# The choice of tokens moves from a stage of its own into the attention's stage

### What is the reference?

```python
xn = _layernorm(x, axis=-1)
x = x + attention(xn) + experts(xn)          # layer 0; layer 1 follows

def experts(xt):                              # T = 8192, E = 8, cap = T // E
    probs = softmax(xt @ Wg)
    _, top_idx = top_k(probs.T, cap)          # the cap best tokens of each expert
    sel[e, top_idx[e]] = True
    masked = where(sel, probs.T, -inf)
    tok2exp = where(sel.any(0), argmax(masked, 0), argmax(probs.T, 0))
    weights = probs[token, tok2exp]
    out = sum over e of where(tok2exp == e, weights, 0) * (gelu(xt @ W1[e]) @ W2[e])
```

### What was edited?

The functions of the choice become parts that the attention's block calls, engine by engine. VectorE makes the first two parts ahead of and behind the small operations of the position table, the third ahead of period -3, and the last two between the first periods; TensorE has the matching sums there. ScalarE, and no longer VectorE and GpSimd, clears the attention's buffers (as copies of a broadcast zero), behind the choice's exponential and ahead of the table of positions. The zero fills of the slots leave the first stage; they are issued in the attention's block from a cleared half of `kz`. Large buffers of the choice lie in buffers of the attention. Its two banks of PSUM are halves of the scores' banks. The semaphores of the choice are now cleared behind the attention's block.

```diff
-            sp.wait_ge(zero_ready, 1 + BASE)
-            fills = slots_in[0:SLOTS, :].rearrange("(p r) d -> p (r d)", p=P)
-            for u in range(FILLS):
-                to = slice(u * (SLOTS // FILLS), (u + 1) * (SLOTS // FILLS))
-                sp.dma_start(fills[:, to], zero[:, :]).then_inc(filled, 16)
...
-            sp.wait_ge(filled, 16 * FILLS + BASE)
...
+    return Parts(shift_probs, search, find_limits, pick, place, exp_probs, sum_counts, sum_ties, sum_slots, slots_ready)
...
-    for b in (-3, -2, -1, 0):
+    for b in (-3, -2, -1):
         period(b)
+        between(b)
+    period(0)
...
         def _(pool):
...
-            pool.memset(mrow[:, :, :, :], 0.0).then_inc(zeroed, 1)
-            pool.memset(vs[:, :, :, :, :], 0.0).then_inc(zeroed, 1)
...
+            def between(b):
+                if b == -1:
+                    pool.wait_ge(choice.slots_ready, 1 + BASE)
+                    pool.wait_ge(filled, 16 * FILLS + BASE)
...
         def _(sp):
-            sp.wait_ge(kz_zero, 5 + G + BASE)
+            sp.wait_ge(kz_zero, 4 + BASE)
+            fills = slots_in[0:SLOTS, :].rearrange("(p r) d -> p (r d)", p=P)
+            for u in range(FILLS):
+                to = slice(u * (SLOTS // FILLS), (u + 1) * (SLOTS // FILLS))
+                sp.dma_start(fills[:, to], kz[:, 1].bitcast(F32).rearrange(...)[:, 0:SLOTS // FILLS]).then_inc(filled, 16)
+            sp.wait_ge(kz_zero, 5 + BASE)
...
             prepare(0, 0, first=True)
+            sp.wait_ge(filled, 16 * FILLS + BASE)
             prepare(1, 1)
...
         def _(dve):
+            choice.shift_probs(dve)
...
-            dve.memset(one_rows[:, :], 1.0).then_inc(kz_zero, 1)
-            dve.memset(ks[:, :, :, :].bitcast(F32), 0.0).then_inc(kz_zero, 1)
-            for par in range(2):
-                dve.memset(qs[:, par].bitcast(F32), 0.0).then_inc(kz_zero, 1)
-            dve.memset(kz[:, 0].bitcast(F32), 0.0).then_inc(kz_zero, 1)
+            choice.search(dve)
             dve.wait_ge(pe_turned, 1 + BASE)
             dve.tensor_tensor(pe_bo[:, :, :], ...).then_inc(dve_set, 1)
+            choice.limit(dve)
...
-                if f and not p and u < G:
-                    dve.memset(kz[:, 1, u].bitcast(F32), 0.0).then_inc(kz_zero, 1)
...
+            def between(b):
+                if b == -3:
+                    choice.pick(dve)
+                if b == -2:
+                    choice.place(dve)
...
         def _(act):
+            choice.exp_probs(act)
+            act.wait_ge(nought_ready, 1 + BASE)
+            nothing = lambda n: nought[:, :].broadcast_to([P, n])
+            for par in range(2):
+                act.activation(kz[:, par].rearrange("p g j k -> p (g j k)"), nothing(G * 4 * SEQ),
+                               ACT.Copy).then_inc(kz_zero, 1)
+            for t in (ks, qs):
+                act.activation(t[:, :, :, :].rearrange("p a g k -> p (a g k)"), nothing(2 * G * SEQ),
+                               ACT.Copy).then_inc(kz_zero, 1)
+            act.activation(one_rows[:, :], nought[0:2, :].broadcast_to([2, G * SEQ]), ACT.Copy, bias=1.0).then_inc(kz_zero, 1)
+            act.activation(mrow[:, :, :, :].rearrange("p t h r -> p (t h r)"), nothing(2 * HEADS * 32), ACT.Copy).then_inc(zeroed, 1)
+            act.activation(vs[:, :, :, :, :].rearrange("p a t h r -> p (a t h r)"), nothing(4 * HEADS * 32), ACT.Copy).then_inc(zeroed, 1)
...
         def _(pe):
             pe.wait_ge(pe_ready, 1 + BASE)
...
             last.then_inc(pe_turned, 1)
+            choice.sum_counts(pe)
             pe.wait_ge(setup, 17 + BASE)
             pe.wait_ge(dve_set, 1 + BASE)
...
+            def between(b):
+                if b == -3:
+                    choice.sum_ties(pe)
+                if b == -2:
+                    choice.sum_slots(pe)
...
+    release(nc, held)
...
-            norm_block(nc, core, x, pack, slots_in)
-            choice_block(nc, core)
+            norm_block(nc, core, x, pack)
             attention_block(nc, core, slots_in, stack)
```

More of the change, by code:

```diff
@@ L12 @@
+import collections
 import math
@@ L313, in norm_block, with choice_parts @@
     release(nc, held)
-def choice_block(nc, core):
+Parts = collections.namedtuple("Parts", "shift_probs search limit pick place exp_probs sum_counts sum_ties sum_slots slots_ready")
+def choice_parts(nc, core, ctx, held, ps, ps_n, room):
     DIGITS = 3
     VALUE_BITS = 30
[L323 to L388, removed]
-            for m in range(DIGITS):
[L390 to L427, removed]
-            c.link(dve.tensor_tensor(a[:, :, :], probs[:, :, :], sel[:, :, :], ALU.mult))
-            c.link(dve.scalar_tensor_tensor(flat(a), flat(sel), -1.0, flat(a), ALU.add, ALU.add))
-            c.link(dve.tensor_reduce(row[:, :], a[:, :, :], AX.X, ALU.max))
-            c.link(dve.tensor_scalar(row[:, :], row[:, :], 0.0, -4.0, ALU.is_ge, ALU.mult))
-            c.link(dve.tensor_tensor(work[:, :, :], probs[:, :, :], over(row), ALU.add))
-            c.link(dve.tensor_tensor(a[:, :, :], a[:, :, :], work[:, :, :], ALU.max))
-            c.link(dve.tensor_reduce(core.weight[:, :], a[:, :, :], AX.X, ALU.max))
-            c.link(dve.tensor_tensor(work[:, :, :], a[:, :, :], over(core.weight), ALU.is_equal))
-            c.link(dve.tensor_tensor(work[:, :, :], work[:, :, :],
-                                     field(core, "rev_expert").unsqueeze(1).broadcast_to([P, TILES, E0]), ALU.mult))
-            c.link(dve.tensor_reduce(row2[:, :], work[:, :, :], AX.X, ALU.max))
-            dve.tensor_tensor(work[:, :, :], work[:, :, :], over(row2), ALU.is_equal).then_inc(picked, 1)
-            dve.wait_ge(placed, 1 + BASE)
-            c.link(dve.tensor_copy(flat(scan[:, 0]), ps_n[:, :]))
-            running_sum(c)
-            c.link(dve.tensor_scalar(tiles_of[:, :], scan[:, 0, TILES - 1, :], 1.0 / SLOT_TILE, 0.5 - 0.5 / SLOT_TILE,
-                                     ALU.mult, ALU.add))
-            c.link(dve.tensor_scalar(tiles_of[:, :], tiles_of[:, :], 12582912.0, None, ALU.add))
-            c.link(dve.tensor_scalar(tiles_of[:, :], tiles_of[:, :], -12582912.0, None, ALU.add))
-            c.link(dve.tensor_copy(ends[:, 0, :], tiles_of[:, :]))
-            for m in range(3):
-                step, old, new = 1 << m, ends[:, m % 2], ends[:, (m + 1) % 2]
-                c.step(dve.tensor_copy(new[:, 0:step], old[:, 0:step]))
-                c.link(dve.tensor_tensor(new[:, step:E0], old[:, step:E0], old[:, 0:E0 - step], ALU.add))
-            c.link(dve.tensor_tensor(starts[:, :], ends[:, 1], tiles_of[:, :], ALU.subtract))
-            c.link(dve.tensor_scalar(starts[:, :], starts[:, :], float(SLOT_TILE), None, ALU.mult))
-            c.link(dve.tensor_tensor(flat(scan[:, 1]), flat(scan[:, 0]), ps_n[:, :], ALU.subtract))
-            c.link(dve.tensor_tensor(flat(scan[:, 0]), flat(scan[:, 1]), ps[:, :], ALU.add))
-            c.link(dve.tensor_tensor(a[:, :, :], scan[:, 0], starts[:, :].unsqueeze(1).broadcast_to([P, TILES, E0]), ALU.add))
-            c.link(dve.tensor_tensor(a[:, :, :], a[:, :, :], work[:, :, :], ALU.mult))
-            c.link(dve.tensor_reduce(row2[:, :], a[:, :, :], AX.X, ALU.add))
-            c.link(dve.tensor_copy(core.slot[:, :], row2[:, :]))
-            c.link(dve.tensor_tensor(passed[:, :, :], ends[:, 1].unsqueeze(1).broadcast_to([P, SLOT_TILES, E0]),
-                                     field(core, "positions")[:, 0:SLOT_TILES].unsqueeze(2).broadcast_to([P, SLOT_TILES, E0]),
-                                     ALU.is_le))
-            c.link(dve.tensor_reduce(owner_f[:, :], passed[:, :, :], AX.X, ALU.add))
-            c.link(dve.tensor_scalar(core.owner[:, :], owner_f[:, :], float(E0 - 1), None, ALU.min))
-        @block.scalar
-        def _(act):
-            act.wait_ge(shifted, 1 + BASE)
-            act.activation(work[:, :, :], work[:, :, :], ACT.Exp).then_inc(exped, 1)
-        @block.tensor
-        def _(pe):
-            same = field(core, "same_expert")
-            pe.wait_ge(probs_ready, 1 + BASE)
-            for q in range(4):
-                last = pe.transpose(ps[:, q * P:(q + 1) * P],
-                                    probs[:, 16 * q:16 * q + 16, :].rearrange("p t e -> p (t e)"), ident)
-            last.then_inc(turned, 1)
-            with pe.Fori(0, STEPS) as i:
-                pe.wait_ge(counted, DIGITS * i + DIGITS + BASE)
-                pe.matmul(ps_n[:, 0:DIGITS], same, count[:, :], start=True, stop=True).then_inc(summed, 1)
-            pe.wait_ge(counted1, 1 + BASE)
-            pe.matmul(ps_n[:, 0:1], same, count[:, 0:1], start=True, stop=True).then_inc(summed1, 1)
-            pe.wait_ge(chosen, 1 + BASE)
-            for m in range(2):
-                last = pe.transpose(ps[:, m * P:(m + 1) * P], wide[:, m, :], ident)
-            last.then_inc(back, 1)
-            pe.wait_ge(tied_ready, 1 + BASE)
-            pe.matmul(ps[:, :], field(core, "before"), flat(tied), start=True, stop=True)
```

(189 more changed lines are left out.)

13 lines of the change are left out of this document (6 added, 7 removed).

### What does the profiler show before the change?

The page is one execution under the profiler, slowest core; times in us unless marked ns, Lnnn a source line. Parts: engine busy times, 40 slices in busy tenths (PEclk is TensorE's granted clock), DMA queues, the critical chain, the costliest instruction groups (busy, mean ns, idle before and its releaser), DMA issues.

```text
span 2102.4 us, 42854 instructions
## 1 busy us (share of the span) xinstructions
PE 1788.6 (85%) x12976; PEld 1329.1 (63%) x12976; DVE 1759.3 (84%) x3794; ACT 1155.3 (55%) x1854; POOL 572.8 (27%) x803
## 2 busy tenths in 40 slices
PE   7121999999999996893999999999999999899997
PEld 6110565556555564673777777877777777677775
DVE  6565788888888884342999999999999999999997
ACT  3000455555555554340766676766767666767675
POOL 3002244544454444003113031221221211312210
PEclk9985899999999998896999999999999999999999
DMA  6101333333333330562233333333333323333322
GB/s 230 42 0 42 105 108 109 100 101 102 111 103 98 105 108 14 152 175 55 82 93 90 95 95 95 100 92 92 86 102 85 107 80 98 87 96 87 101 83 69
DMA packets 162663, 198.38 MB, mean 94 GB/s; under 512 B 18704, under 2 KB 105712, under 8 KB 162272
## 3 DMA queue, kind: packets, MB, share of 16 engines
q1 hardware_dynamic: 158368, 188.17, 30.8%
q0 software_dynamic: 4160, 8.53, 1.6%
HBM read 125.15 MB, written 54.53 MB: 85 GB/s over the span
## 4 chain that ended last, share of the span: by engine, by line
DVE 21%; PE 18%; issue 7%; ACT 4%; DMA 3%; POOL 1%; SPq 0%; DVEq 0%; POOLq 0%; ACTq 0%
PE s_ps_d L2029 6%; DVE s_gh L1659 5%; DVE s_gh L1669 4%; DVE s_h L1674 3%; PE s_ps_c L1943 2%; DMA s_rows<-kq_dram 2%; DVE s_fmax L1694 2%; PE s_ps_u L134 1%; ACT s_h L1811 1%; DMA kq_dram<-s_kq_hi 1%; PE s_ps_u L136 1%; PE s_ps_u L135 1%; PE s_ps_n L1975 1%; DVE s_h L1665 1%; PE s_ps_c L1934 1%
## 5 line engine op out<-in xcount | busy, mean ns | idle before, releaser
L813 DVE TENSOR_REDUCE a_mx<-a_ps_a 128x2 f32<-128x512 f32 x512 | 328.2, 682 | 74.1 <-PE a_ps_a L975 70.3
L909 ACT ACTIVATE a_ex<-a_ps_s 128x1024 f32<-128x1024 f32 x256 | 262.0, 1024 | 185.3 <-PE a_ps_s L996 182.2
L2029 PEld LDWEIGHTS s_ps_d<-pack,s_h 128*128 128x128 f32 x2048 | 255.5, 191 | 99.3 <-DVE s_h L1674 56.0
L2029 PE MATMUL s_ps_d<-pack,s_h 128*128 128x128 f32 x2048 | 281.4, 280 | 36.3 <-DVE s_h L1674 21.4
L1811 ACT ACTIVATE s_h<-s_ps_u,s_half_ub 128x512 f32<-128x512 f32 x256 | 176.1, 688 | 175.7 <-PE s_ps_u L136 175.1
L1816 ACT ACTIVATE s_th<-s_ps_g,s_half_b 128x512 f32<-128x512 f32 x256 | 175.1, 684 | 69.7 <-PE s_ps_g L136 43.6
L975 PE MATMUL a_ps_a<-a_kz,a_qs 128*128 128x512 f32 x512 | 186.8, 430 | 23.0 <-DMA a_kz<-a_ks 12.6
L996 PE MATMUL a_ps_s<-a_qm,a_kz 128*128 128x256 f32 x1024 | 191.6, 309 | 0.0
L1659 DVE SCALAR_TENSOR_TENSOR s_gh<-s_ps_g,s_gate_b,s_h 128x512 f32<-128x512 f32 x256 | 190.2, 743 | 1.3 <-ACT s_h L1811 1.2
L1011 PE MATMUL a_ps_o<-a_ex,a_vs 128*32 128x256 f32 x2048 | 163.6, 391 | 3.4 <-ACT a_ex L909 1.3
L1694 DVE TENSOR_REDUCE s_fmax<-s_ps_c 128x16 f32<-128x1024 f32 x128 | 155.3, 1213 | 9.4 <-PE s_ps_c L1943 9.4
(11 more groups left out here) (325 smaller groups left out, 3795.0 us busy)
## 6 DMA issues: line engine op xcount, KB each, us to landing
s_wide_w<-wide_dram SPq DMA_DIRECT2D x192, 256.0 KB, 3.5
s_rows<-kq_dram SPq DMA_DIRECT2D x96, 256.0 KB, 4.1
stack<-a_halves SPq DMA_DIRECT2D x64, 256.0 KB, 2.0
a_kz<-a_ks SPq DMA_DIRECT2D x256, 64.0 KB, 2.1
a_ks<-stack SPq DMA_DIRECT2D x96, 128.0 KB, 2.8
a_qs<-stack SPq DMA_DIRECT2D x96, 128.0 KB, 2.6
kq_dram<-s_kq_hi SPq DMA_DIRECT2D x32, 256.0 KB, 3.7
kq_dram<-s_kq_lo SPq DMA_DIRECT2D x32, 256.0 KB, 3.8
```

What stands on the lines that cost most here:

```text
L813: dve.tensor_reduce(mx[:, r.par, t, 4 * g + 2 * jp:4 * g + 2 * jp + 2], ps_a[place % 2][:, :].rearrange("p (h k) -> p h k", h=2), AX.X, AL ...
L909: act.activation(ex[:, u % 2], ps_s[u % 2][:, :].rearrange("p (j q) -> p j q", j=4), ACT.Exp).then_inc(exped, 1)
L2029: last = pe.matmul(ps_d[:, tiles(t)], h2[:, x % 2, tiles(t)], step(x)[4], start=x == 0 and t == 0, stop=x == STEPS - 1 and t == GROUP - 1, ...
```

### What were the times without the change?

| what | us |
|---|---|
| median time of three runs | 2103.97 |
| time of the profiled execution | 2104.69 |
| its span | 2102.4 |
| PE, DVE, ACT, POOL busy in the span | 1788.6, 1759.3, 1155.3, 572.8 |
| last instruction of the first stage ends (ACT) | 56.70 |
| DMA share from 56 to 58, from 58 to 60 | 0.94, 0.06 |
| first and last instruction of the choice (DVE) | 62.73 to 168.81 |
| first instruction of the attention's stage | 172.34 |
| table of positions made by ACT | 175.79 |
| first projection of the attention on PE | 187.68 |
| first scores on PE | 226.70 |
| granted clock of PE, 120 to 150, 150 to 180, 180 to 220, 220 to 240, 240 to 260 | 0.82, 0.56, 0.50, 0.79, 1.00 |

### Did it help?

New time over old: 0.9905, so faster.

The changed kernel takes 2083.32 us (median of four runs, 2082.33 to 2084.61), the kernel before 2103.77 us in the same comparison. The ratio is 0.9905 with a 95% interval of [0.9893, 0.9917], so the change saves 20.4 us. The profiled span fell from 2102.4 to 2081.6 us.

A forecast was written before the change was run, and what follows sets the result against it. The first 226 us, where engines take turns, set the gain through period -1's start: 61 + 22 + 61.4 + 9 + 16.3 + 6 + 12 = 187.7 us against 210.4, 23 us less 2, giving 2083 us (2076 to 2092).

The forecast's parts named there:

- the start on VectorE of period -1: Third period filling the attention's pipeline: predicted to start at 187.7 us against 210.4, with everything behind keeping its order.
- the wait for the fills: End of the first stage: most of this wait, about 1.5 us, goes, so the new block opens near 61 us.
- The attention's opening: Behind the choice: its barrier (168.8 to 172.3 us), setup and first-key transfers leave the path; keys arrive during the pick.
- the places: Last part of the choice on VectorE: predicted to take 12 us.
- The order that costs time: TensorE takes the position table before the probabilities; the search's input stands about 22 us into the block instead of 5.3.
- the clears' move: ScalarE's clears ahead of the position table: 16384 columns at 1024 ns per 1024 columns, at most 16.4 us.
- The search: The choice's search on VectorE: predicted to keep its 61.4 us.
- limits and ties: Between search and pick on VectorE: ties, with a projection ahead of them, take 9 us instead of 7.2.
- the pick: Ahead of the places: 16.3 us, plus its matmuls, about 6 us with period -2's maxima inside.
- steps slowed by TensorE's clock: Way to be slower: 15 search steps lose 0.6 us each (9 us); with doubled clears, 25 us, near 2106 us.
- The allowance for TensorE's clock: 2 us taken off the gain, since the clock, 0.50 through the first periods, may rise later relative to them.

### Why was the prediction right?

The prediction, 2083 us against 2083.32 measured, followed one point in time: the start on VectorE of period -1, the third of the periods that fill the attention's pipeline. Everything behind it was to keep its order. The start was to move from 210.4 to 187.7 us and moved to 188.40 us, 22.0 us earlier. From there to the attention's first exponential it is 17.2 us (before 17.5), from the first to the last exponential 596.6 us (594.5), and from there to the end of the span 1279.4 us (1280.0), so 20.8 us of the 22.0 are left in the span.

The mechanism was right, term by term within about 2 us but for the wait for the fills. That the time came out within 0.3 us is luck: errors of single terms cancel, and the four runs alone lie 2.3 us apart.

**The main cause.** The attention's opening (a barrier, 3.5 us; its setup, 15.3 us; the way of the first keys from their projection to the first maxima, 19.6 us; the maxima of period -2, 3.2 us; together 41.6 us) stood behind the choice before and now runs inside the choice's stage. From the start of the places, the last part of the choice, to period -1 VectorE needs 12.0 us instead of 53.6, 41.7 us less. The stretches from the choice's first instruction to the places grew by 20.8 us, and that first instruction comes 1.1 us sooner; this leaves the 22.0 us. The largest piece is the first keys' way. With the settling of ties and the places put ahead of all periods, so that the keys start behind them, the kernel took 2096.25 us, 12.9 us more; there the keys needed 10.4 us through DRAM and back while VectorE had little to do. So nearly two thirds of the 20.4 us hang on the keys starting early. The overlap is with transfers and with other engines, not with VectorE's two short waits for TensorE's sums, which gave back under 2 us. What the barrier or the setup is worth by itself was not tried.

**The order that costs time.** The prediction said that TensorE takes the position table ahead of the probabilities, that ScalarE makes the table only behind its clears of the attention's buffers, and that the input of the choice's search would thus stand 22 us into the block instead of 5.3. It stood 20.7 us in. With the table made ahead of the clears and nothing else changed, the kernel took 2071.29 us, 12.0 us less. TensorE idled 24.7 us ahead of the table's transposes (the change of blocks included), while the probabilities had been ready since 67.93 us; four transposes of 1.1 us in all stood second in its list. That matmuls keep the order of the program on this engine is also what the Trainium skill says (TensorE: Matmul & The Clock Gate, section "Step-by-step: what each phase is for"); the trace agrees, as the probabilities' transposes start at 81.23 us, behind the table's at 80.75 us.

**Who clears.** The prediction gave no gain to the clears' move as such, but sized them at up to 16.4 us by the rate of an exponential (1024 ns for 1024 columns). They took 14.3 us, from 63.61 us to the next work at 77.90 us. With the clears back on VectorE and GpSimd the kernel took 2082.19 us, the same within the interval: the memsets, which held VectorE for 13.9 us ahead of the search, cost what ScalarE's clears cost ahead of the table.

**The other terms.** The search was forecast at 61.4 us and took 63.4; limits and ties 9 and 8.4; the pick, which settles the ties, with the maxima of period -2 behind it 22.3 and 22.3; the places 12 and 12.0. The search is 2.0 us longer because each of its steps takes 4.13 us instead of 4.03 and the first 4.33 (together 1.7 us), and VectorE's sum for the table (0.3 us) was put in front of its end. The prediction had named steps slowed by TensorE's clock as a way to lose; it is not what happened, as VectorE's wait for TensorE's sum is 0.60 us in a step before and after. The 0.1 us lie in VectorE's own idle time at the turn of the loop, 0.49 us instead of 0.39. They show in every variant, whoever clears and whenever, so the clears are not their cause; what is stays open.

**A term that was right only in sum.** The wait for the zero fills of the slots at the end of the first stage was put at 1.5 us, with the new block to open near 61 us. It opened at 61.6 us, but the fills alone were worth 4.2 us: with them put back, the choice's first instruction stood at 65.85 us and the kernel took 2088.48 us, 5.2 us more. The fall of the DMA share at 58 us had been taken for the end of the wait, though transfers went on until 60 us. Behind the same fills the small block of the choice had opened at 62.73 us, so the joined block opens 3.1 us later than it. That was not foreseen, it hid the error, and its cause was not tried. This agreement is luck.

**The allowance for TensorE's clock.** The prediction took 2 us off the gain for a clock that may rise later, seen from period -1. It did not. The granted clock was 0.50 (1.2 GHz, the lower of its two levels) until 205.0 us and 1.00 (2.4 GHz) from 205.5 us on, 16.6 to 17.1 us behind the start of period -1; before, it was 0.50 until 228.0 us and 1.00 from 228.5 us on, 17.6 to 18.1 us behind it. Shortly ahead of the rise TensorE had been busy for 12.8 of 14 us in both (190 to 204 us; before, 212 to 226 us). The 2 us were lost later, between the attention's first exponential and its last (596.6 us instead of 594.5). So this allowance came out right for another reason than the one it was given for, which is luck too.

### What carries over to other kernels?

When a serial stage is laid over the setup of the next one, follow each engine's list: an engine works in the order of its list, and one early item that waits for a slow helper (here a table behind 14.3 us of clears) holds up everything behind it, even a 1 us job that is ready. Look for transfers with a long way (here 10.4 us through DRAM) and start them ahead of work that can hide them; that is worth more than filling the waits of a few microseconds between the parts. And a stage's end should be read by its last transfer and not by the fall of the DMA share: here transfers went on at 0.06 of the share from 58 to 60 us, and moving them gained 4.2 us where 1.5 had been read.
